# First cross attention: context 1's statistics in halves, GpSimd takes weight remainders and latents, turned copies ahead of column remainders

**Trace summary.** One profiled execution on the slowest core, in us unless ns is written; L12 is line 12 of the kernel. 1 busy time (PEld: TensorE's weight loads), 2 busy tenths in 40 slices (PEclk: granted clock), 3 DMA queues, 4 the chain that ended last, 5 costly groups with the idle time before them and its releaser, 6 DMA issues.

```text
span 470.1 us, 8626 instructions
## 1 busy us (share of the span) xinstructions
PE 417.6 (89%) x3368; PEld 320.7 (68%) x3368; DVE 343.3 (73%) x854; ACT 206.8 (44%) x408; POOL 89.7 (19%) x116
## 2 busy tenths in 40 slices
PE   5998999999999999637689867999997978999993
PEld 2886888888888888312443535766775555899993
DVE  5887989977867631789751268899985777868773
ACT  4636353345432101157212057878880350557560
POOL 7160098570000000000000047056001000000000
PEclk9999999999999999897889997999999998999999
DMA  7991200000000200998072299742246000058700
GB/s 254 355 270 39 91 0 2 0 1 0 2 0 1 89 1 16 382 378 297 1 268 91 63 224 337 183 133 50 91 137 223 1 2 1 0 179 294 246 0 25
DMA packets 38602, 55.61 MB, mean 118 GB/s; under 512 B 1408, under 2 KB 31632, under 8 KB 38560
## 3 DMA queue, kind: packets, MB, share of 16 engines
q1 hardware_dynamic: 38560, 55.04, 37.5%
HBM read 54.77 MB, written 0.26 MB: 117 GB/s over the span
## 4 chain that ended last, share of the span: by engine, by line
PE 71%; DVE 17%; issue 7%; ACT 3%; DMA 1%; POOL 1%; POOLq 0%; DVEq 0%; ACTq 0%
PE bank L1887 12%; PE scores L1848 9%; PE scores L2395 6%; PE bank L2241 3%; PE scores L2224 3%; PE scores L2209 3%; PE bank L2224 3%; PE scores L1870 3%; PE bank L2413 2%; PE scores L2413 2%; PE scores L1744 2%; PE scores L2135 2%; PE bank L1903 2%; PE bank L1889 1%; PE bank L1916 1%
## 5 line engine op out<-in xcount | busy, mean ns | idle before, releaser
L1532 DVE CUSTOM_DVE_ANT_0 sb_wA<-scores,sb_maskb 128x1024 f32<-128x1024 f32 x32 | 38.9, 1217 | 4.8 <-PE scores L2209 4.8
L752 ACT ACTIVATE sb_prob<-scores,sb_nmax 128x1024 f32<-128x1024 f32 x16 | 17.8, 1112 | 55.3 <-DVE sb_nmax L1156 54.9
L1744 PE MATMUL scores<-sb_identb 128*128 128x512 bf16 x123 | 35.1, 448 | 7.7 <-DVE sb_arena_o L1420 5.8
L1848 PE MATMUL scores<-sb_cols_hi,sb_qs 128*128 128x512 f32 x128 | 39.1, 407 | 1.1 <-ACT sb_prob L754 1.1
L907 ACT ACTIVATE sb_wA<-sb_wA,sb_nmax 128x1024 f32<-128x1024 f32 x32 | 36.8, 1151 | 5.1 <-DVE sb_nmax L1532 4.0
L587 POOL TENSOR_TENSOR sb_rstd<-sb_var,sb_half 128x2 f32<-128x2 f32 (+1 forms) x5 | 3.9, 774 | 170.4 <-DVE sb_var L1042 120.0
L1744 PEld LDWEIGHTS scores<-sb_identb 128*128 128x128 bf16 x123 | 13.6, 112 | 25.9 <-issue 14.8
L1887 PE MATMUL bank<-sb_pt,sb_ctx 128*128 128x256 f32 x128 | 29.0, 379 | 0.0
L1150 DVE TENSOR_REDUCE sb_mx<-scores 128x1 f32<-128x1024 f32 x16 | 19.6, 1222 | 12.7 <-PE scores L1856 12.7
L1848 PEld LDWEIGHTS scores<-sb_cols_hi,sb_qs 128*128 128x128 f32 x128 | 23.0, 189 | 6.9 <-ACT sb_prob L754 1.7
L1887 PEld LDWEIGHTS bank<-sb_pt,sb_ctx 128*128 128x128 f32 x128 | 23.7, 190 | 2.9
(11 more groups left out here) (525 smaller groups left out, 1136.9 us busy)
## 6 DMA issues: line engine op xcount, KB each, us to landing
sb_ctx<-in_ctx SPq DMA_DIRECT2D x6, 1024.0 KB, 9.3
sb_xnt<-in_ctxt SPq DMA_DIRECT2D x32, 128.0 KB, 6.3
sb_ring<-in_w1b SPq DMA_DIRECT2D x4, 1024.0 KB, 9.5
sb_ring<-in_w2b SPq DMA_DIRECT2D x4, 1024.0 KB, 11.9
sb_wA<-in_w1b SPq DMA_DIRECT2D x4, 1024.0 KB, 5.2
sb_wA<-in_w2b SPq DMA_DIRECT2D x4, 1024.0 KB, 8.1
sb_ring<-in_w2a SPq DMA_DIRECT2D x3, 1024.0 KB, 7.5
sb_ring<-in_w1a SPq DMA_DIRECT2D x2, 1024.0 KB, 7.3
```

The lines of the kernel that those rows point to most:

```text
L1532: v.tensor_tensor_reduce(smd[:, k % SCORE_BUFFERS, :], pair, maskb[:, :], -1.0 / 16.0, -MASKED * 100.0, ALU.add, ALU.min, nmax[:, k:k + 1] ...
L1744: mm(bank, identb[:, :], identb[:, :].unsqueeze(1).broadcast_to([P, 4, P]), start=True, stop=True)
L1848: mm(bk(j), qs[k % 2][:, part, c, :], columns[:, c, j * 512:(j + 1) * 512], start=n == 0, stop=n == 3 * KC - 1)
```

**Starting point.**

- median of 3 runs: 472.92 us (471.79 to 477.35)
- profiled execution: 471.9 us, span 470.1 us
- TensorE (PE) busy: 417.6 us, 89% of the span
- VectorE (DVE) busy: 343.3 us, 73%
- ScalarE (ACT) busy: 206.8 us, 44%
- GpSimd (POOL) busy: 89.7 us, 19%
- granted TensorE clock, mean: 0.971

**Task.**

```python
xn = layernorm(ctx)               # 4 x 1024 x 256, context
ln = layernorm(latents)           # 4 x 64 x 256
q = ln @ Wq + bq
k, v = split(concat([xn, ln]) @ Wkv + bkv)
x = softmax(q @ k.T / sqrt(128)) @ v @ Wo + bo
```

**Change tried.** Four things are done. GpSimd takes over two of the four weight remainders (quarters 2 and 3), the latents less the bias and the ones row of the turned probabilities. The statistics and roots of context 0 are made in two halves, and those of context 1 too, with the second half behind the first row maximum. Two turns of context 0 go ahead of the first folds on TensorE, with their copies and remainders on ScalarE and VectorE. In the loop over tiles, two fold copies go behind the exponential of tile 1, and VectorE copies turned probabilities before it makes column remainders. One semaphore is renamed to make room for a new one.

```diff
 # GpSimd
-ctx_root(0).then_inc(sem["ctx_rstd"], 1)
+for i in (2, 3):
+    part = slice(i * 256, (i + 1) * 256)
+    pool.wait_ge(sem["wq_hi"], i + 1)
+    pool.tensor_tensor(wq_lo[:, :, part], wq0[:, :, part], wq_hi[:, :, part].bitcast(F32), ALU.subtract).then_inc(sem["wq_rest"], 1)
+for i in range(2):
+    part = slice(i * KT // 2, (i + 1) * KT // 2)
+    pool.wait_ge(sem["ctx_var"], i + 1)
+    pool.tensor_tensor(rstd[:, part], var[:, part], half[:, part], ALU.pow).then_inc(sem["ctx_rstd"], 1)
+pool.wait_ge(sem["lat_done"], 2)
+for c in range(KC):
+    pool.tensor_scalar(lat_less[:, c, :, 0:N], lnt[:, c, :]..., col("bm", c), None, ALU.subtract)
+pool.tensor_copy(lat_less[:, :, :, N], ...).then_inc(sem["lat_done"], 1)
 pool.wait_ge(sem["lat_done"], 3)
+pool.memset(pt[N:N + 1, :, 8, :], 1.0).then_inc(sem["consts"], 1)
+pool.wait_ge(sem["consts"], 4)
 # ScalarE
+prep_evac(0, 0)
+prep_evac(0, 1)
 f_evac(0)
 f_evac(1)
 queries_hi(0)
-for f in range(4):
-    prep_evac(0, f)
+prep_evac(0, 2)
+prep_evac(0, 3)
...
-    if k == 1:
-        f_evac(6)
-        f_evac(7)
     if k < TILES_A:
         exp_a(k)
-    if k == 0:
-        f_evac(4)
-        f_evac(5)
+    if k < 2:
+        f_evac(2 * k + 4)
+        f_evac(2 * k + 5)
 # VectorE
-for i in range(4):
+for i in range(2):
     # weight remainder of quarter i
-ctx_stats(0, 0, KT)
-# lat_less, its last column, the ones row of pt
-v.wait_ge(sem["ctx_rstd"], 1)
+ctx_stats(0, 0, KT // 2)      # each half gives ctx_var for context 0
+ctx_stats(0, KT // 2, KT)
 for k in range(KT):
+    if k in (0, KT // 2):
+        v.wait_ge(sem["ctx_rstd"], 1 + k // (KT // 2))
     # norm of row block k of context 0
...
+columns_lo(0, 0)
+columns_lo(0, 1)
 queries_lo(0)
-for f in range(4):
-    columns_lo(0, f)
+columns_lo(0, 2)
+columns_lo(0, 3)
...
-ctx_stats(1, 0, KT)
+ctx_stats(1, 0, KT // 2)
...
-first = {0: lambda: qb_evac(4, TILES_A), ...}
+def first_tile():
+    qb_evac(4, TILES_A)
+    ctx_stats(1, KT // 2, KT)
+first = {0: first_tile, ...}
...
-    for b, f in preps(k, 0):
-        columns_lo(b, f)
     if 1 <= k <= TILES_A:
         pt_evac(k - 1, 0)
         pt_evac(k - 1, 1)
+    for b, f in preps(k, 0):
+        columns_lo(b, f)
 # TensorE
+prep(0, 0)
+prep(0, 1)
 fold(0)               # waits for query copy 1 (before: all 8)
 fold(1)               # waits for query copy 2 (before: all 8)
-for f in range(4):
-    prep(0, f)
+prep(0, 2)
+prep(0, 3)
```

More of the change, by code:

```diff
@@ L96 @@
     "yd_psum", "maskb", "qe_psum", "kbe_lower", "kbe_upper", "ke_done", "se_psum", "se_sub", "expe_done", "sums_psum", "wq_hi", "pte_done",
-    "oe_psum", "oe_done", "wq_lo", "lg_psum", "lg_sub", "lg_exp", "gate_done", "gT_psum", "gT_done", "hf_psum",
+    "wq_rest", "oe_done", "wq_lo", "lg_psum", "lg_sub", "lg_exp", "gate_done", "gT_psum", "gT_done", "hf_psum",
     "hf_done", "hf_lo", "w2_hi", "w2_lo",
@@ L589, in ctx_root @@
             def ctx_root(b):
-                pool.wait_ge(sem["ctx_var"], b + 1)
+                pool.wait_ge(sem["ctx_var"], b + 2)
                 return pool.tensor_tensor(rstd[:, :], var[:, :], half[:, :], ALU.pow)
@@ L596, in ctx_norm @@
                     ctx_root(b).then_inc(sem["ctx_rstd"], 1)
-                    pool.wait_ge(sem["ctx_rstd"], 2)
+                    pool.wait_ge(sem["ctx_rstd"], 3)
                 else:
@@ L622, in _ @@
             pool.wait_ge(sem["consts"], 3)
-            ctx_root(0).then_inc(sem["ctx_rstd"], 1)
+            for i in (2, 3):
[7 more added lines that the diff above has]
+            pool.wait_ge(sem["lat_done"], 2)
+            at, _ = COLS["bm"]
+            for c in range(KC):
+                pool.tensor_scalar(lat_less[:, c, :, 0:N], lnt[:, c, :].rearrange("p (b n) -> p b n", b=B), col("bm", c), None, ALU.subtract)
+            pool.tensor_copy(lat_less[:, :, :, N], cols[:, at:at + KC].unsqueeze(2).broadcast_to([P, KC, B])).then_inc(sem["lat_done"], 1)
             pool.wait_ge(sem["lat_done"], 3)
+            pool.memset(pt[N:N + 1, :, 8, :], 1.0).then_inc(sem["consts"], 1)
+            pool.wait_ge(sem["consts"], 4)
             latent_keys(0)
@@ L1066, in ctx_stats @@
                     ins = v.bn_aggr(mv[:, k, :], stats[:, k, :])
-                if hi == KT:
+                if b == 0:
+                    link(ins)
+                    v.tensor_scalar(var[:, lo:hi], mv[:, lo:hi, 1], EPS, None, ALU.add).then_inc(sem["ctx_var"], 1)
+                elif hi == KT:
                     link(ins)
@@ L1097, in _ @@
                 v.tensor_tensor(wq_lo[:, :, part], wq0[:, :, part], wq_hi[:, :, part].bitcast(F32), ALU.subtract).then_inc(sem["wq_lo"], 1)
-            ctx_stats(0, 0, KT)
[L1100 to L1104, removed]
-            v.wait_ge(sem["ctx_rstd"], 1)
+            ctx_stats(0, 0, KT // 2)
+            ctx_stats(0, KT // 2, KT)
             for k in range(KT):
+                if k in (0, KT // 2):
+                    v.wait_ge(sem["ctx_rstd"], 1 + k // (KT // 2))
                 ins = v.tensor_scalar(ctx(0)[:, k, :], ctx(0)[:, k, :], mv[:, k, 0:1], rstd[:, k:k + 1], ALU.subtract, ALU.mult)
@@ L1262, in vo_evac @@
                 v.tensor_copy(wvo[:, :, :], bk(5).rearrange("p (g n) -> p g n", g=G)).then_inc(sem["small_done"], 1)
-            ctx_stats(1, 0, KT)
+            ctx_stats(1, 0, KT // 2)
             def ctx_half():
-                v.wait_ge(sem["ctx_rstd"], 2)
+                v.wait_ge(sem["ctx_rstd"], 3)
                 for k in range(KT // 2, KT):
@@ L1271, in ctx_half @@
                 ins.then_inc(sem["ctx_first"], 1)
-            first = {0: lambda: qb_evac(4, TILES_A), 9: lambda: wt_evac(1)}
+            def first_tile():
+                qb_evac(4, TILES_A)
+                ctx_stats(1, KT // 2, KT)
+            first = {0: first_tile, 9: lambda: wt_evac(1)}
             between = {0: ctx_half, 4: lambda: weight_scales(0, 4), 5: lambda: weight_scales(4, 8), 6: lambda: ctx_stats(3, 0, 4),
@@ L1615, in _ @@
             inverses(eb[:, 0:512], 3, (bk(4), bk(6), bk(7)))
-            v.wait_ge(sem["oe_psum"], 2)
+            v.wait_ge(sem["ob_psum"], 4)
             v.tensor_tensor(oe.rearrange("p g n -> p (g n)"), bk(5), eb[:, 0:512], ALU.mult).then_inc(sem["oe_done"], 1)
@@ L1783, in _ @@
             for h in range(H0):
-                pe.wait_ge(sem["wq_lo"], 1 + h // 2 + 1)
+                if h < 4:
+                    pe.wait_ge(sem["wq_lo"], 1 + h // 2 + 1)
+                else:
+                    pe.wait_ge(sem["wq_rest"], h // 2 - 1)
                 if h >= 2:
@@ L1796, in fold @@
                 if h < 2:
-                    pe.wait_ge(sem["q_done"], H0)
+                    pe.wait_ge(sem["q_done"], h + 1)
                 elif h not in (4, 5):
@@ L1883, in pv_a @@
                     pe.wait_ge(sem["lat_done"], 5)
+                    pe.wait_ge(sem["consts"], 4)
                 if m >= 2:
@@ L2316, in _ @@
             pair_sums(pte_evacuated, 1, (bk(6), bk(7)), pte)
-            pair_products(pte_evacuated, lambda a, r: vbe[:, a, r, :], bk(5), pte, "oe_psum")
+            pair_products(pte_evacuated, lambda a, r: vbe[:, a, r, :], bk(5), pte, "ob_psum")
             pe.wait_ge(sem["oe_done"], 1)
```

**Estimate beforehand.** Short waits between engines were taken to set the pace in the first 46 us, with TensorE gapless from 56 to 130 us. Gains less what is given back summed to about 0.9 us of 472.92: 472.0 us, range 470.0 to 474.0.

**Outcome.** The kernel needs nearly the same time, 0.49% less.

The changed kernel takes 472.12 us in the median of 20 runs (470.44 to 476.32); the kernel before, run beside it 20 times, takes 475.58 us (471.79 to 478.41). The ratio is 0.9951, with a 95% interval of 0.9931 to 0.9971. By the ratio the gain is 0.0049 x 475.58 = 2.3 us, by its interval 1.4 to 3.3 us. The median of the first three runs of before, 472.92 us, lay low in the spread of the 20.

What follows compares the result with a forecast made beforehand.

Steps and rivals of the forecast that it cites:

- the wait ahead of the second tile: TensorE ahead of tile 1's scores: its 0.55 us wait for the exponential goes, scores start some 1.2 us earlier.
- The gap ahead of the folds: TensorE idle while ScalarE copies the last query psum: two turns of context 0 fill it, about 0.6 us won.
- VectorE was to end context 0 about 3 us sooner: VectorE ahead of the folds: freed of two weight remainders and the latents, it ends context 0 about 3 us sooner.
- That part is given back behind the first maximum: Behind tile 0's maximum: second statistics half and GpSimd's root (1.64 us) delay VectorE; tile 1's maximum only about 0.7 us earlier.
- The exponential of tile 1, no longer behind two fold copies: Tile 1 in the loop: its exponential no longer waits for two fold copies, perhaps 0.15 us more won.
- the vanished wait of 1.33 us for turned copies: TensorE in the loop: the 1.33 us wait vanishes, but tile 2's exponential ends at nearly the same moment; little gain.
- The way to slower: GpSimd's root pushes context 1's half and tile 1's maximum back 1.64 us; with the earlier gain lost, about 474.5 us.
- the loop's order alone: Rival, loop over tiles: the new order there makes the gain; no chance given.
- The spread of runs: Rival, whole kernel: the measured 0.995 is only the spread of runs; no chance given.
- A lower mean clock in the runs of before: Rival, TensorE: the gain comes from its clock's lower level, 1.2 instead of 2.4 GHz; no chance given.

**Why the prediction was right in direction and too small in size.**

The forecast was a small gain, 0.9 us, through waits of TensorE ahead of the second score tile; the measured gain is 2.3 us (1.4 to 3.3). The place was right; of its terms, the wait ahead of the second tile was put too small, and a second wait ahead of the first tile was left out. That the time itself came out where it was forecast, at 472.12 us for 472.0, is chance: the forecast counted from a median of three runs, 472.92 us, and over 20 runs the kernel before takes 475.58 us.

The main cause that the traces show is TensorE's waiting time between its query products and the scores of the second tile (tile 1, counted from 0). From the end of the query products, tile 0 starts after 4.86 us instead of 6.00, tile 1 after 11.93 instead of 13.95, tile 3 after 27.52 instead of 28.96, and the first attention's output ends after 167.66 us instead of 169.11. Some of these 1.45 us may come from the query products themselves, which took 7.90 us in this execution and 6.51 before. With the statistics of context 1 made whole again and query products as fast as before, the output ended after 167.80 us, so 1.31 us do not hang on that. Ahead of the end of the query products nothing is won: it came at 16.70 us there and at 16.73 before. Behind tile 3 nothing more is won or lost: TensorE is busy without a gap from 56 to 130 us in both.

With only the part ahead of the first scores changed (GpSimd's share, context 0 in halves, two turns, which transpose the context, ahead of the folds), the output ended after 167.73 us, which is 1.38 of the 1.45 us. With only the loop changed (the other half of the change) it ended after 169.51 us. The times do not separate the two: their ratios are 0.9979 (0.9951 to 1.0008) and 0.9984 (0.9954 to 1.0014). That the part ahead of the first scores makes most of the gain rests on the traces, one execution of each kernel.

Step by step:

- The gap ahead of the folds was put at 0.6 us, to be filled with two turns. It had that size: between the start of the last query product and TensorE's next instruction there were 0.93 us before, and 0.30 us with whole statistics and equally fast query products. But tile 0 came 0.94 us earlier there (5.06 instead of 6.00), and 1.14 us earlier in the changed kernel. What the forecast lacked is a second wait, in the timeline of before: the weight load for the second pair of turns waited 0.27 us for context 0's norm.

```profile
20.25 0.42 PEld L1778 LDWEIGHTS bank<-sb_ident,sb_ctx 128*128 128x128 f32 x4 [0.27 <-DVE sb_ctx L1108]
```

- VectorE was to end context 0 about 3 us sooner. With equally fast query products its norm ended at 18.48 us instead of 20.19: 1.7 us, enough for the turns to follow 0.30 us behind the start of the last query product.
- The wait behind the folds, ahead of tile 1, was put at 0.55 us, the idle column's figure. This was undersized: from tile 0 to tile 1 the kernel went from 7.95 to 7.07 us, 0.88 us. Without a wait tile 1's scores start 1.65 us after the folds do (29.06 to 30.71), but the profile lets the folds end only after 1.99 us. A wait read from that modelled end is 0.3 us too short.
- That part is given back behind the first maximum was right, and larger than forecast. The statistics' second half and GpSimd's root (1.67 us) stand ahead of VectorE's half of context 1, which waits 0.78 us for them; from tile 1 to tile 2 the kernel takes 7.91 us instead of 7.31. With the statistics of context 1 whole again the kernel kept its speed (471.93 us, ratio 0.9954): from tile 0 on, its tile 1 came 0.70 us later, and its tile 2 0.05 us earlier. So by the traces the halving is worth nothing.
- The exponential of tile 1, no longer behind two fold copies, was put at 0.15 us. That fits: with whole statistics, the new order of copies brought tiles 2 and 3 forward by 0.13 and 0.18 us.
- That the vanished wait of 1.33 us for turned copies is hardly time was right: the exponential of tile 2 ends that late, and TensorE waits 1.28 us for it instead. From tile 2 to tile 3 the kernel takes 7.68 us, before 7.70.
- The way to slower, the root on VectorE's path with the gain ahead of it lost, came only in its first half: the root is on the path, but tile 2 gives back no more than 0.60 of the 2.02 us won.

The rivals: the loop's order alone took 0.47 us off the stretch (169.51 against 169.98 with only a semaphore renamed, both at a low clock around 30 us), but 0.1 to 0.2 us on top of the new start, so by the traces it is not the main cause. The spread of runs is ruled out as the only cause, since the interval of the ratio lies below 1, that of the kernel with whole statistics too, and a kernel with only the renamed semaphore gave 1.0002. A lower mean clock in the runs of before is not the only cause either: among runs with a mean granted clock of 0.964 to 0.967, 14 of the kernel before have a median of 475.7 us and 13 of the changed kernel 471.8 us. Whether the clock adds to the gain stays open. Its mean was 0.965 over the changed kernel's 20 runs, and for the kernel before 0.961 over 35 runs and 0.964 over another 23, so it moves by itself. Nor do the times tell if the gain is more than the 1.3 to 1.45 us of the traces: the lower end of the interval, 1.4 us, is about that.

**What to carry to other kernels.**

Where an engine takes its work in the order of the program, give it work that is ready ahead of work that waits: here two groups of turns ahead of the folds, and a wait for the query copies that are needed instead of all eight, start the first tile some 1 us earlier. Work moved from ahead of one wait to behind it is won only if nothing waits there: the halved statistics won 0.70 us at tile 1 and had lost it at tile 2. And for a change of a few microseconds in a span of 470, compare stretches of two traces from a common event, and get the size of the time from many runs.

**What the runs showed of the hardware.**

TensorE's speed in the same early stretch differs between executions. In three of eight profiles (the changed kernel, the one with only the part ahead of the first scores changed, and the kernel before with one wait shortened) the first 15 to 18 query products start 0.21 us apart, against 0.12 us in the others, though TensorE's instructions ahead are the same. Two rows of the changed kernel's timeline:

```profile
11.90 0.41 PE L1811 MATMUL scores<-sb_lnt_lo,sb_wq_hi 128*128 128x256 f32 x1
12.12 0.41 PE L1811 MATMUL scores<-sb_lnt_hi,sb_wq_lo 128*128 128x256 f32 x1
```

and the same two products before:

```profile
10.79 0.28 PE L1790 MATMUL scores<-sb_lnt_lo,sb_wq_hi 128*128 128x256 f32 x1
10.91 0.28 PE L1790 MATMUL scores<-sb_lnt_hi,sb_wq_lo 128*128 128x256 f32 x1
```

The query products then take 7.8 to 8.1 us instead of 6.5. The windows of the changed kernel print a granted clock of 1.00 there, so this loss is in the products' distance, not in the clock's column or its mean. The Trainium skill, "TensorE: Matmul & The Clock Gate", Part 1, says that the number of slow products at a kernel's start varies from run to run of the same kernel. The traces fit that, with 15 to 18 slow query products in three of them; each is of another kernel, so no run here shows it for one and the same.

In the other five profiles, whose query products were fast from the start, the granted clock fell to its lower level (1.2 GHz, 0.50 in the windows) near 29 us in three: with only the semaphore renamed, with only the loop changed, and with dense products added. It fell behind 64 products of one column (in the last of the three with the dense ones among them). It stayed at 1.00 in the kernel before, in the changed kernel with whole statistics, and in the three profiles with slow query products, all of which run the same 64 products. With only the semaphore renamed the fall cost 0.87 us.
